# Expert blocks of a two-layer mixture of experts: products kept in PSUM, and another order of the output projections

**Profiler page.** The page is one execution under the profiler, slowest core; times in us unless marked ns, Lnnn a source line. Parts: engine busy times, 40 slices in busy tenths (PEclk is TensorE's granted clock), DMA queues, the critical chain, the costliest instruction groups (busy, mean ns, idle before and its releaser), DMA issues. The chain is left out here.

```text
span 2328.1 us, 28615 instructions
## 1 busy us (share of the span) xinstructions
PE 1674.2 (72%) x9564; PEld 1305.8 (56%) x9564; DVE 1341.4 (58%) x2560; ACT 873.3 (38%) x1526; POOL 617.1 (27%) x406
## 2 busy tenths in 40 slices
PE   2979788985887468888899401244079899899990
PEld 0425242522777357777787301234079899899990
DVE  6374756566566646666666476998333344334464
ACT  0574747473443134344444102221034334334340
POOL 0001010101234533333333373414711011101155
PEclk7999999898899779999999755555589899999995
DMA  6600000000001343333443131011222212222135
GB/s 221 225 1 1 1 0 0 0 1 27 1 35 38 138 151 124 117 121 134 135 135 109 57 94 67 0 37 54 91 67 83 68 31 82 68 76 74 32 109 154
DMA packets 116385, 172.22 MB, mean 74 GB/s; under 512 B 9913, under 2 KB 84025, under 8 KB 116033
## 3 DMA queue, kind: packets, MB, share of 16 engines
q1 hardware_dynamic: 104000, 137.37, 17.8%
q0 software_dynamic: 12288, 33.57, 4.6%
HBM read 108.73 MB, written 62.18 MB: 73 GB/s over the span
## 5 line engine op out<-in xcount | busy, mean ns | idle before, releaser
L1955 PE MATMUL ex_dd<-w_part,ex_aT 128*108 128x256 f32 (+1 forms) x3408 | 454.2, 291 | 69.5 <-DVE ex_aT L2037 69.1
L1955 PEld LDWEIGHTS ex_dd<-w_part,ex_aT 128*108 128x108 f32 (+1 forms) x3408 | 426.0, 184 | 89.2 <-DVE ex_aT L2037 87.5
L1895 POOL TENSOR_TENSOR w_part<-staging,w_part 128x2048 fp32r<-128x2048 f32 (+1 forms) x58 | 229.3, 3973 | 724.8 <-ACT w_part L1975 724.8
L2037 DVE TENSOR_TENSOR ex_aT<-ex_a,ex_aT 128x432 fp32r<-128x432 f32 (+1 forms) x284 | 328.4, 1169 | 153.9 <-ACT ex_aT L1984 151.1
L1942 PE MATMUL ex_gp<-ex_hT,w_part 128*128 128x432 f32 (+1 forms) x1704 | 378.5, 374 | 17.6 <-issue 13.7
L1942 PEld LDWEIGHTS ex_gp<-ex_hT,w_part 128*128 128x128 f32 x1704 | 324.0, 192 | 48.1 <-issue 18.4
L1993 ACT ACTIVATE ex_a<-ex_gp 128x432 f32<-128x432 f32 x192 | 102.1, 532 | 332.8 <-PE ex_gp L1942 299.7
L2062 DVE COPY ex_ysb<-ex_dd 108x512 f32<-108x512 f32 (+1 forms) x94 | 65.0, 691 | 222.9 <-PE ex_dd L1955 219.9
L1984 ACT ACTIVATE ex_aT<-ex_a 128x432 fp32r<-128x432 f32 (+1 forms) x284 | 162.2, 580 | 43.5 <-DVE ex_a L2044 43.5
L1282 POOL DMA_INDIRECT slots<-dn_hall,put x128 | 134.6, 1052 | 134.9 <-DVEq L1591 97.8
L486 POOL TENSOR_TENSOR at_oT<-at_sums,at_den 128x512 f32<-128x512 f32 x16 | 20.3, 1270 | 457.8 <-DVE at_den L838 430.8
(11 more groups left out here) (277 smaller groups left out, 2627.6 us busy)
## 6 DMA issues: line engine op xcount, KB each, us to landing
slots<-zero SPq DMA_DIRECT2D x70, 256.0 KB, 3.1
staging<-L_ffn_w SPq DMA_DIRECT2D x16, 1024.0 KB, 9.1
staging<-L_ffn_gate_w SPq DMA_DIRECT2D x23, 512.0 KB, 4.8
staging<-L_ffn_up_w SPq DMA_DIRECT2D x23, 512.0 KB, 5.9
staging<-L_ffn_down_w SPq DMA_DIRECT2D x23, 512.0 KB, 7.0
ex_rows<-slots SPq DMA_DIRECT2D x23, 512.0 KB, 3.9
y<-ex_ysb SPq DMA_DIRECT2D x23, 512.0 KB, 3.0
ex_rows<-slots SPq DMA_DIRECT2D x24, 432.0 KB
```

Source lines behind the costliest of these rows:

```text
L1895: i = pool.tensor_tensor(w_part[par][:, 1, c], staging[par % AHEAD][:, c], w_part[par][:, 0, c].bitcast(F32), ALU.subtract)
L1955: mm = pe.matmul(dd[u][0:R, t * D:(t + 1) * D], aT[:, pa, k, c:c + R], w_out(par, pw, k), start=k == 0 and q == 0, stop=k == FK - 1 and q ...
L2037: dve.tensor_tensor(aT[:, 1, f, :], a[:, f % NA], aT[:, 0, f, :].bitcast(F32), ALU.subtract).then_inc(a_done, 1)
```

**Timings so far.**

- median of 3 runs: 2325.03 us (2324.03 to 2329.64)
- the profiled execution, span: 2328.1 us
- TensorE busy in it: 1674.2 us (72%)
- layer 0 blocks, 1000 to 1200 us: TensorE busy 91%, granted clock 1.00
- layer 1 blocks, 1760 to 2200 us: 864 gate matmuls in 440 us, so 18 blocks at 24.4 us
- one layer 1 gate phase: 48 weight loads of 128x128 in 9.31 us
- row transposes of a layer 1 block: 8 in 0.90 us
- layer 0, 900 to 1200 us: 15 blocks, 20.0 us each
- layer 0, six gate or up matmuls of 512 columns: 1.36 us from the start of one six to the next

**Computes.**

```python
# layer 0: 4096 tokens, width 256, inner width 512
g = jax.nn.silu(jnp.einsum('th,ehi->tei', xf, gate_w))
u = jnp.einsum('th,ehi->tei', xf, up_w)
combined = jnp.einsum('tei,eih,te->th', g * u, down_w, w)   # w is zero but for the two chosen experts
...
# layer 1: 4096 tokens, width 256, inner width 1024, capacity 1281 rows per expert
buf = jnp.zeros((E, capacity, H), x.dtype).at[flat_e, slot].add(dispatched)
h = jax.nn.silu(jnp.einsum('ech,ehf->ecf', buf, w1))
out_buf = jnp.einsum('ecf,efh->ech', h, w2)
```

**Patch.**

`expert_blocks` becomes two functions. In layer 0 (`gated_blocks`) the product silu(gate) x up is written back into the `up` bank in PSUM, and rounding and rest read it there; TensorE now waits for the rest (`a_done`) of `f - 2` before it starts the banks of `f`. The output projection has the inner index `k` outermost instead of innermost. In layer 1 (`wide_blocks`) silu is written back into its own gate bank, and the output projection has the weights as the stationary operand and all 432 rows of the block as the moving one, into two banks `yp`; these are copied to SBUF, transposed back by TensorE with 8 transposes (into the `tp` banks) and copied to `ysb`. The first gate bank of the next block stands ahead of these transposes. The semaphores of the attention are also allocated and cleared in another way.

```diff
 def gated_blocks(nc, A, env):              # layer 0, TensorE
             def body(n, i, s):
...
                 for f in range(FK):
-                    pe.wait_ge(a_ready, n * FK + f + 1)
+                    pe.wait_ge(a_done, n * FK + f + 1)
+                    for m, to in enumerate((gp, upp)):
+                        for k in range(KD):
+                            c = (m * KD + k) * FF + f * P
+                            for q, (pw, ph) in enumerate(PASSES):
+                                mm = pe.matmul(to[f % 2][:, :], w[:, pw, c:c + P], hT[:, ph, k, :],
+                                               start=k == 0 and q == 0, stop=k == KD - 1 and q == 2)
+                    mm.then_inc(gu_ready, 1)
...
-                for u in range(2):
-                    pe.wait_ge(dd_done, 2 * n + u + 1)
-                    for t in range(2):
-                        for k in range(FK):
-                            c = (2 * u + t) * R
-                            if c == 0:
-                                pe.wait_ge(a_done, n * FK + k + 1)
+                for k in range(FK):
+                    pe.wait_ge(a_done, n * FK + k + 1 + 2)
+                    for t in range(TPG):
+                        for q, (pa, pw) in enumerate(PASSES):
+                            mm = pe.matmul(dd[t // 2][:, (t % 2) * D:(t % 2 + 1) * D], aT[:, pa, k, t * P:(t + 1) * P],
+                                           w[:, pw, WIN + k * D:WIN + (k + 1) * D],
+                                           start=t % 2 == 0 and k == 0 and q == 0, stop=k == FK - 1 and q == 2,
+                                           skip_group_check=True)
...
# layer 0, ScalarE
+                def round_a(f):
+                    act.wait_ge(a_ready, n * FK + f + 1)
+                    act.activation(aT[:, 0, f, :], upp[f % 2][:, :], ACT.Copy).then_inc(a_hi, 1)
+                v = next_set(n, 1)
+                for f in range(FK):
+                    act.wait_ge(gu_ready, n * FK + f + 1)
+                    act.activation(silu[:, f % 2], gp[f % 2][:, :], ACT.Silu).then_inc(silu_ready, 1)
+                    if f > 0:
+                        round_a(f - 1)
+                    if f < 2 and v is not None:
+                        round_weights(f, v, 1 - s, i + s + 1)
...
# layer 0, VectorE; a_done starts at 2
+                def rest_of_a(f):
+                    dve.wait_ge(a_hi, n * FK + f + 1)
+                    dve.tensor_tensor(aT[:, 1, f, :], upp[f % 2][:, :], aT[:, 0, f, :].bitcast(F32), ALU.subtract
+                                      ).then_inc(a_done, 1)
+                for f in range(FK):
+                    dve.wait_ge(silu_ready, n * FK + f + 1)
+                    dve.tensor_tensor(upp[f % 2][:, :], upp[f % 2][:, :], silu[:, f % 2], ALU.mult).then_inc(a_ready, 1)
+                    if f > 0:
+                        rest_of_a(f - 1)
...
 def wide_blocks(nc, A, env):               # layer 1, TensorE; a_done starts at NA = 4
+            def gate(n, s, f):
+
+                pe.wait_ge(a_done, n * FK + f + 1)
+                for k in range(KD):
+                    c = k * FF + f * P
+                    for q, (pw, ph) in enumerate(PASSES):
+                        mm = pe.matmul(gp[f % NA][:, 0:BLK], w_part[s // NB1 % 2][:, pw, c:c + P], hT[:, ph, k, :],
+                                       start=k == 0 and q == 0, stop=k == KD - 1 and q == 2)
+                mm.then_inc(g_ready, 1)
...
+                for f in range(1, FK):
+                    gate(n, s, f)
+                if not last(n):
+                    transposes(n + 1, *after(i, s))
+                w = w_part[s // NB1 % 2]
+                for j in range(KD):
+                    pe.wait_ge(yT_done, n * KD + j + 1)
+                    for k in range(FK):
+                        if j == 0:
+                            pe.wait_ge(a_done, n * FK + k + 1 + NA)
+                        c = WIN + k * D + j * P
+                        for q, (pw, pa) in enumerate(PASSES):
+                            mm = pe.matmul(yp[j][:, 0:BLK], w[:, pw, c:c + P], aT[:, pa, k, :],
+                                           start=k == 0 and q == 0, stop=k == FK - 1 and q == 2)
+                    mm.then_inc(y_ready, 1)
+                if not last(n):
+                    opening(n + 1, *after(i, s))
+                for j in range(KD):
+                    pe.wait_ge(yT_done, n * KD + j + 1 + KD)
+                for u in range(2):
+                    for t in (2 * u, 2 * u + 1):
+                        for j in range(KD):
+                            c = (t % 2) * D + j * P
+                            mm = pe.transpose(tp[u][0:R, c:c + P], yT[:, j, t * R:(t + 1) * R], ident[:, :])
+                    mm.then_inc(turned, 1)
...
# layer 1, ScalarE: silu(n, f), then round_a(n, f - 1); the next expert's weights in block 1 of 3, f = 1 and 2
+            def silu(n, f):
+                act.wait_ge(g_ready, n * FK + f + 1)
+                act.activation(gp[f % NA][:, 0:BLK], gp[f % NA][:, 0:BLK], ACT.Silu).then_inc(a_ready, 1)
+
+            def round_a(n, f):
+                act.wait_ge(a_ready, n * FK + f + 1)
+                act.activation(aT[:, 0, f, :], gp[f % NA][:, 0:BLK], ACT.Copy).then_inc(a_hi, 1)
...
# layer 1, VectorE
-                    dve.tensor_tensor(aT[:, 1, f, :], a[:, f % NA], aT[:, 0, f, :].bitcast(F32), ALU.subtract
+                    dve.tensor_tensor(aT[:, 1, f, :], gp[f % NA][:, 0:BLK], aT[:, 0, f, :].bitcast(F32), ALU.subtract
...
+                for j in range(KD):
+                    dve.wait_ge(y_ready, n * KD + j + 1)
+                    dve.tensor_copy(yT[:, j, :], yp[j][:, 0:BLK]).then_inc(yT_done, 1)
```

More of the change, by code:

```diff
@@ L1828, in expert_blocks, with sweep @@
         block = st.enter_context(nc.Block())
[L1829 to L1832, removed]
+        src, dst = env["slots0"].ap(), env["y0"].ap()
+        PIECES = (slice(0, WIN), slice(WIN, WIN + WOUT))
+        PASSES = ((0, 0), (0, 1), (1, 0))
+        def sweep(engine, body):
+            with engine.Fori(0, LOOPS) as i:
+                for s in range(2):
+                    body(i * 2 + s, i, s)
+            for s in range(NBLK - LOOPS * 2):
+                body(LOOPS * 2 + s, LOOPS + s // 2, s % 2)
@@ new lines, in last, with next_set, _, load_weights @@
+        def last(n):
+            return isinstance(n, int) and n == NBLK - 1
+        def next_set(n, k):
+            return None if isinstance(n, int) and n + k >= NBLK else n + k
+        @block.sync
+        def _(sp):
+            def load_weights(v, buf):
+                load_set(sp, A, env, 0, v, buf, w_loaded[buf], lambda: sp.wait_ge(w_ready, v + 1))
+            def load_rows(n, s):
+                at = sp.value_load(env["first_slot"][0:1, bass.ds(n, 1)], min_val=0,
+                                   max_val=E * STRIDE0 + (SPARE0 - 1) * BLK0)
+                sp.wait_ge(rows_used, n + 1)
+                sp.dma_start(rows[:, s % 2], src[bass.ds(at, BLK), :].rearrange("(t p) d -> p t d", p=P)
+                             ).then_inc(rows_loaded[s % 2], 16)
+            sp.sem_inc(w_loaded[0], 16 * N_W)
+            load_rows(0, 0)
+            load_weights(1, 1)
+            def body(n, i, s):
+                if not last(n):
+                    load_rows(n + 1, s + 1)
+                v = next_set(n, 2)
+                if v is not None:
+                    load_weights(v, s)
+                sp.wait_ge(dd_done, 2 * n + 2 + 2)
+                sp.dma_start(dst[bass.ds(n * BLK, BLK), :].rearrange("(t p) d -> p t d", p=P), ysb[:, s]
+                             ).then_inc(y_stored[s], 16)
+            sweep(sp, body)
+            sp.wait_ge(y_stored[0], 16 * (-(-NBLK // 2)) + 16)
+            sp.wait_ge(y_stored[1], 16 * (NBLK // 2) + 16)
@@ new lines, in _, with split, body @@
+        @block.gpsimd
+        def _(pool):
+            pool.sem_inc(w_ready, 2)
+            def split(v, par):
+                for q, c in enumerate(PIECES):
+                    pool.wait_ge(w_hi, 2 * v + q + 1)
+                    i = pool.tensor_tensor(w_part[par][:, 1, c], staging[par][:, c],
+                                           w_part[par][:, 0, c].bitcast(F32), ALU.subtract)
+                i.then_inc(w_ready, 1)
+            def body(n, i, s):
+                v = next_set(n, 1)
+                if v is not None:
+                    split(v, 1 - s)
+            sweep(pool, body)
@@ new lines, in _, with transposes, body @@
+        @block.tensor
+        def _(pe):
+            pe.sem_inc(dd_ready, FREE)
+            pe.sem_inc(rows_used, 2)
+            def transposes(n, i, s):
+                pe.wait_ge(hT_done, n * KD + KD)
+                pe.wait_ge(rows_loaded[s], 16 * (i + 1))
+                for t in range(TPG):
+                    for j in range(KD):
+                        m = pe.transpose(tp[j][:, t * P:(t + 1) * P], rows[:, s, t, j * P:(j + 1) * P], ident[:, :])
+                m.then_inc(rows_used, 1)
```

(147 more changed lines are left out.)

184 lines of the change are left out of this document (75 added, 109 removed).

**Outcome.** New time over old: 1.0157, so slower.

The kernel after takes 2359.38 us (median of 4 runs, 2358.29 to 2363.45), the one before 2324.53 us (now over 4 runs): a ratio of 1.0157, 95% interval 1.0137 to 1.0178, so 35 us slower. The profiled execution has a span of 2361.7 us beside 2328.1 us.

The account below looks back on a forecast made before the run. TensorE was taken to bound both expert stages. Before 2325 us, plus 62 for layer 0, minus 43 for layer 1, gave 2344, raised to 2348 us for possible clock drops; range 2320 to 2400, slower 0.70.

Parts of the forecast that it names:

- The new wait of layer 0: Layer 0 gate banks of f = 2 and f = 3: TensorE waits 2.3 us before each, 4.6 us a block more.
- The wait taken away in layer 0: Layer 0 output projection: k outermost removes TensorE's wait of 1.9 us a block (28.7 over 15).
- The clock of layer 0: Layer 0's new gaps might pull the clock down: 40 us or more on top, so the forecast leaned to 2348.
- Layer 1: Layer 1 expert blocks: 43 us less in all, from projection, blocks where GpSimd splits weights, and fewer clock drops.
- The blocks with the rounding of weights: Seven layer 1 blocks: the 3.1 us stand and clock drop shrink, about 2.6 us left; 25 us gained.
- The projection: Layer 1 output projection: 96 matmuls of 10.7 us become 9.3 plus 0.9 for transposes; 0.4 us a block, 10 us in all.
- The reading behind the blocks with weights: Layer 1: VectorE's rest from SBUF crawls while GpSimd splits weights; rests read from PSUM are not slowed so.
- The other side: Layer 1 old projection: if 0.129 us a matmul is true cost, not clock, about 70 us saved, time 2317 us; no chance given.

**Why the prediction was right.**

The measured outcome, 35 us slower, has one main cause: in layer 0 TensorE now waits, before the gate banks of `f = 2` and `f = 3` of each block, for a rest that stands behind the next product in the queues of ScalarE and VectorE. With only the order on these two engines changed (round and subtract `f` right behind its own product) the kernel took 2250.36 us instead of 2359.38. Layer 0 lost 74 us and layer 1 gave 43. The direction and the mechanism were forecast; that the number, 2348, came within 12 us owes something to luck, since three terms were off by 7 to 36 us and in part made up for each other. Point by point:

**The new wait of layer 0** was read as the chain silu, product, rest behind the bank just filled, 2.3 us twice a block, 106 us in 23 blocks. It stands in the trace of after, with an idle time of 2.01 us on the matmuls and 2.43 us on the weight loads, 46 times. Measured by runs: with the waits filled by unread matmuls, so that the clock stayed up, the blocks of layer 0 took 510.6 us; with the k-outermost projection alone, on the kernel before and so without such waits, 411.3. The waits cost 99 us. The step was right in mechanism and close in size. Its four terms (0.2, 0.60, 0.69 and 0.68 us) add up to 2.17 us and not to 2.3, and 2.17 is what the trace shows: the gate matmuls start 3.53 us behind the `up` matmuls before them (1056.12 to 1059.65) instead of 1.36. That makes 100 us in 46 waits, and bears out the 99 from two kernels that differ in more than the waits.

**The wait taken away in layer 0** was put at 44 us. It is worth more: with the k-outermost projection alone the kernel became 66 us faster, and the blocks of layer 0 61 us shorter (472.5 to 411.3). The size was taken from the idle time of the matmuls, 28.7 us in 15 blocks. The ends of matmuls in a profile are modelled, so this idle time is too short by what a modelled end reaches past the start of a next matmul (six matmuls of 512 columns are listed as 1.52 us long, and the next six start after 1.36). Two other prices come closer. The first is the idle time of the weight loads in the same window of the kernel before, 900 to 1200 us; the second is the distance between starts, here in one block:

```profile
L1955 PEld LDWEIGHTS ex_dd<-w_part,ex_aT 128*128 128x128 f32 x688 | 87.2, 194 | 37.1 <-DVE ex_aT L2037 37.1
...
1057.12 0.60 PE L1955 MATMUL ex_dd<-w_part,ex_aT 128*128 128x256 f32 x3
...
1058.83 0.62 PE L1955 MATMUL ex_dd<-w_part,ex_aT 128*128 128x256 f32 x3 [1.12 <-DVE ex_aT L2037]
...
1060.23 0.62 PE L1955 MATMUL ex_dd<-w_part,ex_aT 128*128 128x256 f32 x3 [0.78 <-DVE ex_aT L2037]
...
1061.02 1.22 PE L1955 MATMUL ex_dd<-w_part,ex_aT 128*128 128x256 f32 x8 [0.17 <-DVE ex_aT L2037]
```

37.1 us over 15 blocks is 2.5 us a block, 57 us in 23. By the starts, nine matmuls took 3.9 us (1057.12 to 1061.02) where the kernel after needs 0.12 us for each (48 in 5.84 us), so this block lost 2.8 us, and 23 such blocks 65. For the new wait the idle time of the weight loads is too long (46 x 2.43 = 112 us, against 99 measured), and the starts are right.

**The clock of layer 0** was left out of the sum, with "40 us or more on top" if the new gaps pull it down, and only 4 us of that in the point forecast. They do pull it down: behind the second wait of a block the granted clock was 0.77 and 0.62 for some five microseconds, 0.93 over the stage, and 1.00 with the waits filled. The blocks were then 35.5 us shorter. This was the term that was mis-sized. It and the projection's larger gain cancelled in part: 99 + 36 - 61 = 74 us for layer 0, where the sum had 62. Before the change, three waits of 1.1, 0.8 and 0.2 us in a block had left the clock at 0.99; that two of 2.0 us would not could have been feared from the trace but not read in it.

**Layer 1** was put at 43 us less, of which 10 us for the projection, 25 us for the blocks with weights and the rest, 8 us, for fewer clock drops, without a row for it. With layer 1 alone changed the kernel was 40 us faster, and in the traces the blocks gave 43. The total was right by parts that were not:

- The blocks with the rounding of weights lost their wait of over 3 us. With in-place silu alone they gave 24 us, as forecast, and the kernel was 23 us faster. In the kernel after, with the new projection too, four of the seven fell to the low clock again behind waits of 0.8 and 1.2 us (one of the seven with layer 1 alone changed), and beyond what every block gained the seven gave 15 us.
- The projection was undersized, at 0.4 us a block: plain blocks went from 21.5 to 20.4 us, 26 us in 24 blocks. The old 96 matmuls took 11.4 us in a plain block (1910.54 to 1921.95 below) and not the 10.7 that one window of 5 us had suggested.
- Two waits of 7.2 and 6.4 us at the start of the loop, for nothing that the profile shows, went with the change: 18 us that the prediction did not have. With in-place silu alone they stayed, so they went with the other parts of the layer 1 change; how is open.
- The last two blocks lost 5.7 and 4.7 us in waits, and some 5 us more by slower gate matmuls behind them, which the prediction did not have either: VectorE's additions of the first expert choice now stand ahead of the rests that TensorE waits for.

18 + 26 + 15 - 15 = 44 us is the sum of these, beside the 43 of the traces. A plain block of the kernel before:

```profile
1900.46 9.56 PE L1942 MATMUL ex_gp<-ex_hT,w_part 128*128 128x432 f32 x48
...
1910.54 11.57 PE L1955 MATMUL ex_dd<-w_part,ex_aT 128*108 128x256 f32 x96
1921.95 9.56 PE L1942 MATMUL ex_gp<-ex_hT,w_part 128*128 128x432 f32 x48
```

The reading behind the blocks with weights, that a rest read from PSUM is not slowed by GpSimd's work, holds: it takes 0.61 us for 432 columns throughout (0.595 to 0.611), where before five rests from SBUF took 10.87 us beside GpSimd and single ones 0.61 us without it. The Trainium skill, "SBUF — State Buffer", section "Who interferes with whom", states that a VectorE instruction with two inputs in SBUF contends with a GpSimd instruction that reads SBUF, and that one with at most one such input, outside VectorE's two-port modes, does not. The traces agree, with means of 1.82 us for 512 columns from SBUF and 0.68 from PSUM.

**The other side**, a layer 1 that gains 70 us and a time of 2317 us, did not come: layer 1 gave 40. A matmul of the old projection took 0.119 us in a plain block (11.4 us for 96) and not the mean of 0.129, in which the blocks at a low clock are counted too.

**What to carry to other kernels.**

Before a buffer is dropped and a producer made to wait for the last reader of its bank, write down the order of each consumer's queue. With two banks, work on the item just produced that stands ahead of the last read of the older item ties the producer to its own newest output. Layer 1 of this kernel has the same order with four banks, and TensorE waited there only in the seven blocks with weights and in the last two. Price a wait of TensorE by the distance between the starts of the matmuls around it, less their usual pace, and add what the clock takes behind it. A change of many parts should be timed part by part: here one half gave 40 us, and the order of two queues in the other half cost 113 us in its blocks (546.1 against 433.0).

**What the runs showed of the hardware that was not expected.**

Two idle stretches of TensorE of 2.0 us, three microseconds of nearly full work apart, brought the granted clock from 1.00 to 0.77 and 0.62 in the following windows in the kernel after. Waits of up to 1.1 us in layer 0 before the change, and of 0 and 0.64 us with the order changed, left it at 0.99 and 1.00. But the length of a wait alone does not tell: in layer 1 of the kernel after, the same two waits of 0.83 and 1.2 us were followed by 0.50 in one block (1868.0 to 1870.9 us) and by 1.00 in another (1933.5 to 1936.5 us). Work whose result nobody reads kept the clock of layer 0 at 1.00 and made its blocks 35.5 us shorter than those in which TensorE stood still.
